# One sweep fewer in the eigenvalue search of a graph network kernel, with the root taken from a straight line

## The chip, the cores and the metric

The kernel runs on one core of a Trainium2 chip. The metric is the device time of one execution in microseconds (us). Five engines work side by side: TensorE (PE, matrix products), VectorE (DVE), ScalarE (ACT), GpSimd (POOL) and SyncE (SP, which only starts transfers here). They meet through semaphores.

## The reference

Four graph layers are applied to `x` (16 batches, 512 nodes, 128 features), each followed by `x = layernorm(x + layer(x))`. Cut to what matters here:

```python
# layer 0: two graph convolutions, then for p = 1..4 an LSTM over windows of p nodes
h = relu(einsum('ts,bsh->bth', adj, x @ Wg0 + bg0))
h = relu(einsum('ts,bsh->bth', adj, h @ Wg1 + bg1))
for p in range(1, 5):
    wins = h[:, :nw * p, :].reshape(Bv * nw, p, Hd)
    h = h.at[:, idx, :].set(lstm_last(Wih[p-1], Whh[p-1], bih[p-1], bhh[p-1], wins))
# layer 2: needs the eigenvectors of the 512 x 512 normalised Laplacian of the graph
L_norm = d_inv_sqrt[:, None] * (diag(deg) - A) * d_inv_sqrt[None, :]
_, U = eigh(L_norm)
```

The eigenvalues depend on `adj` alone, layer 0 on `x`, `adj` and its weights; so the two can run at the same time, and the kernel does that.

## The kernel before, in words

The program is a row of stages. `laplacian` and `tridiagonal` reduce the matrix to a diagonal and an off-diagonal. `eigenvalues_and_recurrence`, the stage that is changed, finds the 512 eigenvalues on DVE while PE, ACT and POOL compute layer 0 as background. `add_turned` and `layer_norm` follow, then the eigenvectors, layers 1 to 3 and the output.

**The search.** DVE holds 60 trial values (`L = C * CUTS`, 4 eigenvalues by 15 cuts) on each of 128 partitions. One *sweep* runs a three-term recurrence over the tridiagonal matrix from both of its ends at once (`H` = 256 rows each way) and counts how many eigenvalues lie below each trial value. The first sweep lays one grid over the whole spectrum; each of the following `ROUNDS` = 3 sweeps divides the bracket of each eigenvalue by 16. The three run in a hardware loop on DVE (L1202), the rows of a sweep are unrolled. At the end the bracket's middle is taken (L1216, L1217).

**The block.** A sweep is cut into 32 *blocks* of 8 rows, 128 blocks in all (`BLOCKS`, L735). In each block DVE writes 8 rows of polynomial values into one of two `poly` buffers (L1144, L1152) and rescales the last two by a power of two, `size` (L1149 to L1163). ACT then takes the signs (L1050, the *sign step*) into one of two `sign` buffers, PE adds neighbouring signs (L951, L952), ACT takes the absolute value (L1056, the *abs step*), and PE adds that to `total` (L961). After 32 blocks DVE waits for `total` (L1182, L1183), joins the two halves (`meet`, L1171 to L1181) and counts. After the first sweep there is a further step in which DVE and PE assign grid points to eigenvalues (`passed`, L1196, and L942).

**The background.** PE's part of layer 0 is a list of pieces, each with a planned cost: 10 pieces that turn weights; the convolutions, 16 rounds of four pieces (L869, L879 with L880, L888, L898); and the gates of the LSTMs, `recurrent_units`, in four groups by window length *s*: 48 gates at s = 1 (one product each, L914), and for s = 2, 3, 4 gates of the first time step (L914) and of later ones (L914 and L919). In block j, between L952 and L961, PE works through a *share*: pieces until the cost spent reaches the total (602.3) times (j+1)/(BLOCKS-2) (L954). Four PSUM banks (`ring`) take the results, so a gate waits until the gate four places ahead has been read. ACT reads the pieces of block j's share after the sign step of block j+1 (L1052); for an LSTM unit it then also computes a `tanh` (`squash`, L1022) between two POOL products, `cell` and `state` or `h` (L1075 to L1093). Each engine goes through its list in order.

So three chains are linked block by block: DVE may end block j+1 only when ACT has taken the signs of block j (`poly_free`), ACT takes signs only into a buffer that PE has finished with (`sign_free`), and PE ends its share only when ACT has emptied the banks.

## Time and profile before

| what | value |
|---|---|
| median of 3 runs | 4454.74 us (4454.61 to 4456.65) |
| profiled execution, first to last instruction (its own time; no other is listed for it) | 4459.5 us |
| DVE busy, share of the span | 3543.7 us, 79% |
| PE busy, share of the span | 3280.6 us, 74% |
| ACT, POOL busy | 1487.5 us, 954.0 us |

The changed stage lies between 2341.0 and 3372.2 us of that span, 23% of it. In the profile an engine's busy time is the sum of its instructions; `idle before` names what ended the idle time in front of an instruction. PE's matrix products are pipelined and their ends are modelled, so the distance from one start to the next says more than a duration.

### The profile page before, as it was taken

Reading aid. Unit: us, or ns where it says so; the run is one execution under the profiler, and the core shown is the slowest. Engines: PE = TensorE matmul, PEld = TensorE weight load, DVE = VectorE, ACT = ScalarE, POOL = GpSimd, SP = SyncE. Lnnn points to the kernel's source line nnn. Section 1 sums busy time; section 2 is a strip of 40 time slices with the busy share of each in tenths; the row PEclk is TensorE's granted clock in tenths of the full one; section 3 lists DMA queues with packets and bytes.
Section 4 is the critical chain, followed back from the end, with each engine's and each line's share of the span. In section 5 each row is a group of like instructions: output and inputs, shape, how many; then the busy total and the mean of one; then the engine's idle time right before and its main releaser. Section 6 shows DMA issues by size and latency. Waiting matters only on the chain. (4 is left out here: it accounts for less than half of the span.)

```text
span 4459.5 us, 78862 instructions
## 1 busy us (share of the span) xinstructions
PE 3280.6 (74%) x21600; PEld 2313.2 (52%) x21600; DVE 3543.7 (79%) x21227; ACT 1487.5 (33%) x5242; POOL 954.0 (21%) x3459
## 2 busy tenths in 40 slices
PE   4777776666666666677777878677893899979986
PEld 4676675555556656666663333233222466644643
DVE  6888888888887777777779999999997899422366
ACT  2333333333333333333323436444442111160504
POOL 2232232233333333322220014322330000000000
PEclk9955555555555555555558989899996899969976
DMA  2000000000000000000000000000000000000001
GB/s 77 2 2 2 2 2 2 2 1 2 2 1 1 1 1 1 1 1 1 1 1 1 1 1 1 1 1 1 1 1 0 1 1 1 1 1 0 1 0 38
DMA packets 14203, 17.75 MB, mean 4 GB/s; under 512 B 407, under 2 KB 10046, under 8 KB 13758
## 3 DMA queue, kind: packets, MB, share of 16 engines
q1 hardware_dynamic: 13758, 12.67, 1.0%
q8 instruction: 175, 2.87, 0.3%
q14 instruction: 270, 2.21, 0.2%
HBM read 8.47 MB, written 4.19 MB: 3 GB/s over the span
## 5 line engine op out<-in xcount | busy, mean ns | idle before, releaser
L623 PE MATMUL totals<-pp_sum,ones 128*128 128x2 f32 x768 | 225.4, 363 | 393.3 <-DVE pp_sum L429 393.3
L1144 DVE SCALAR_TENSOR_TENSOR lanes<-lanes,rows,poly 128x60 f32<-128x60 f32 x2048 | 481.4, 281 | 7.8
L1152 DVE SCALAR_TENSOR_TENSOR poly<-poly,off,lanes 128x60 f32<-128x60 f32 x2048 | 476.5, 269 | 0.0
L584 PEld LDWEIGHTS product<-x_parts,A_parts 128*128 128x128 bf16 x11136 | 426.2, 111 | 56.0 <-DVE A_parts L356 42.8
L584 PE MATMUL product<-x_parts,A_parts 128*128 128x3 bf16 x11136 | 401.1, 167 | 43.0 <-DVE A_parts L356 41.8
L543 POOL TENSOR_SCALAR x_scaled<-vwv,sc 128x4 f32<-128x4 f32 (+3 forms) x510 | 177.5, 348 | 1105.2 <-DVE corr_ae L414 514.1
L623 PEld LDWEIGHTS totals<-pp_sum,ones 128*128 128x128 f32 x768 | 192.3, 311 | 426.1 <-DVE pp_sum L429 426.1
L674 ACT ACTIVATE vwv<-v,sc 128x8 f32<-128x8 f32 (+3 forms) x510 | 152.2, 299 | 620.8 <-DVE sc L409 620.8
L914 PE MATMUL gate_ps<-h_sb,u 128*128 128x512 f32 (+1 forms) x504 | 324.1, 754 | 18.5 <-ACT gate L1032 18.5
L573 PE MATMUL coef<-x_on_pairs_sum,ones 128*128 128x4 f32 (+30 forms) x988 | 306.9, 404 | 41.1 <-ACT x_on_pairs_sum L687 23.9
L577 PE MATMUL row_e<-vwv,first 128*128 128x2 f32 (+28 forms) x924 | 282.5, 396 | 0.0
L573 PEld LDWEIGHTS coef<-x_on_pairs_sum,ones 128*128 128x128 f32 x988 | 247.6, 311 | 62.8 <-ACT x_on_pairs_sum L687 35.1
L1050 ACT ACTIVATE signs<-poly 128x1080 bf16<-128x1080 f32 x128 | 141.1, 1102 | 403.6 <-ACTq L65 403.6
L577 PEld LDWEIGHTS row_e<-vwv,first 128*128 128x128 f32 x924 | 251.9, 332 | 0.0
L683 ACT CAST x_parts<-vwv 128x4 bf16<-128x4 f32 (+2 forms) x384 | 77.4, 202 | 485.6 <-DVE vwv L460 485.6
L562 PE MATMUL totals<-xx_sum,ones 128*128 128x2 f32 x512 | 148.0, 359 | 122.3 <-DVE xx_sum L469 89.3
L687 ACT ACTIVATE x_on_pairs_sum<-vwv,first 128x4 f32<-128x4 f32 (+1 forms) x494 | 147.0, 298 | 264.5 <-DVE vwv L472 264.5
L951 PE MATMUL both_signs<-signs,identb 128*128 128x480 bf16 x256 | 102.0, 398 | 164.8 <-PEq L65 164.7
L562 PEld LDWEIGHTS totals<-xx_sum,ones 128*128 128x128 f32 x512 | 128.0, 309 | 157.6 <-DVE xx_sum L469 119.9
L565 PE MATMUL change<-vwv 128*128 128x2 f32 x764 | 201.6, 357 | 9.0 <-DVE sc L463 8.2
L565 PEld LDWEIGHTS change<-vwv 128*128 128x128 f32 x764 | 182.5, 318 | 29.1 <-issue 9.7
L386 DVE RECIPROCAL sc<-root 128x1 f32<-128x1 f32 x510 | 83.1, 163 | 133.5 <-ACT root L671 127.7
(514 smaller groups left out, 8424.1 us busy)
## 6 DMA issues: line engine op xcount, KB each, us to landing
out_dram<-x_sb SPq DMA_DIRECT2D x4, 1024.0 KB, 7.0
adj_sb<-adj_dram SPq DMA_DIRECT2D x1, 1024.0 KB, 5.7
alpha<-L_gnn_alpha_train_dram SPq DMA_DIRECT2D x1, 256.0 KB
w<-L_gnn_Wg_dram SPq DMA_DIRECT2D x2, 64.0 KB
w<-L_gnn_W_dram SPq DMA_DIRECT2D x2, 64.0 KB
edge_row<-L_gnn_src_dram SPq DMA_DIRECT2D x1, 128.0 KB
edge_row<-L_gnn_dst_dram SPq DMA_DIRECT2D x1, 128.0 KB
x_sb<-x_dram SPq DMA_DIRECT2D x4, 0.5 KB, 10.5
```

Source lines behind the costliest of these rows:

```text
L543: link(pool.tensor_scalar(x_scaled[:, c0:C], x, tau, inv_nb, ALU.mult, ALU.mult))
L562: pe.matmul(norm_of(n), k.ones[:], xx_sum[:], start=True, stop=True).then_inc(norm_ready, 1)
L565: last = pe.matmul(norm_of(n), vwv[:, c, j % 2, 1:2].broadcast_to([P, P]), vwv[:, c, j % 2, 1:3], start=(c == c0), stop=(c == C - 1))
L573: pe.matmul(coef[:, 0:used], k.ones[:], on_pairs_sum[:, 0:used], start=True, stop=True).then_inc(coef_ready, 1)
L577: pe.matmul(row_e[:, 0:2 * count].rearrange("p (j t) -> p j t", t=2), first[:, c, row:row + 1].broadcast_to([P, P]), vwv[:, c, 2:2 + count ...
L584: last = pe.matmul(product[:, r, 0:PARTS], parts[:, i, c, r * P:(r + 1) * P], x_parts[:, c, :], start=(c == c0 and i == 0), stop=(c == C - ...
L623: pe.matmul(totals[:, 0:2], k.ones[:], pp_sum[:], start=True, stop=True).then_inc(dot_ready, 1)
L674: act.activation(vwv[:, c0:C, 2 + j, 0:3:2], v[:, c0:C].unsqueeze(2).broadcast_to([P, n, 2]), ACT.Copy, scale=tau).then_inc(vt_ready, 1)
L687: act.activation(on_pairs_sum[:, 2 * j + 2:2 * j + 2 + 2 * new].rearrange("p (j t) -> p j t", t=2), vwv[:, c, 3 + j - new:3 + j, 1:3], ACT ...
L914: last = pe.matmul(here.rearrange("p (b w) -> p b w", w=u.nw), wih_t[:, w + g, :], windows(u), start=True, stop=(u.t == 0))
L1144: pair(dve.scalar_tensor_tensor(out=term[:, way, :], in0=flat, scalar=rows[:, way, row:row + 1], in1=poly[:, b, way, s + 1, :], op0=ALU.su ...
L1152: pair(dve.scalar_tensor_tensor(out=poly[:, b, way, s + 2, :], in0=poly[:, b, way, s, :], scalar=off2[:, way, row:row + 1], in1=term[:, wa ...
```

## The change

`ROUNDS` goes from 3 to 2, so there are 96 blocks in place of 128. The hardware loop becomes two written-out rounds, `refine`. The first still divides by 16. The last one puts its 15 cuts at both ends and at 13 places inside the bracket (14 parts), keeps the polynomial's value at each cut (`value`) and the sum of the scale exponents (`scales`, one addition in each of its 32 blocks), picks the two cuts round the sign change, brings their values to one scale and takes the root of the straight line between them. ACT gets a loop that empties the banks of a sweep's last share before the next sweep begins. The shares of the background are cut by the same rule from 96 blocks.

```diff
-ROUNDS = 3
+ROUNDS = 2
...
                 act.activation(agree[:], both[:, :, 0:BLOCK * L], ACT.Abs).then_inc(agree_full, 1)
+                while j % (H // BLOCK) == H // BLOCK - 1 and pieces < shares[j]:
+                    pieces += next(work)
...
-            def sweep():
+            def sweep(scaled=False):
...
+                if scaled:
+                    link(dve.memset(scales[:], 0.0))
...
                         take(dve, poly_free)
+                        if scaled:
+                            pair.start(dve.tensor_tensor(scales[:], scales[:], size[:], ALU.add))
                         pair.now(dve.tensor_tensor(poly[:, 1 - b, :, 0:2, :], newest,
...
+                if scaled:
+                    link(dve.tensor_copy(value[:], m[0]))
...
-            with dve.Fori(0, ROUNDS) as _:
-                link(dve.tensor_scalar(width[:], width[:], 1.0 / (CUTS + 1), None, ALU.mult))
-                link(dve.tensor_scalar(steps[:], k.iota[:, 1:CUTS + 1], width[:], None, ALU.mult))
+            def refine(first, pieces):
+
+                link(dve.tensor_scalar(width[:], width[:], 1.0 / pieces, None, ALU.mult))
+                link(dve.tensor_scalar(steps[:], k.iota[:, first:first + CUTS], width[:], None, ALU.mult))
...
-                sweep()
+                sweep(scaled=(first == 0))
...
+            for _ in range(ROUNDS - 1):
+                refine(1, CUTS + 1)
                 link(dve.scalar_tensor_tensor(out=k.lam[:], in0=moved[:], scalar=width[:], in1=k.lam[:],
                                               op0=ALU.mult, op1=ALU.add))
-                link.restart()
-
-            link(dve.tensor_scalar(width[:], width[:], 0.5, None, ALU.mult))
-            link(dve.tensor_scalar(k.lam[:], k.lam[:], width[:], None, ALU.add))
+
+            refine(0, CUTS - 1)
+            whole_scale = fewer[:].rearrange("p g j -> p (g j)")
+            link(dve.tensor_tensor(whole_scale, scales[:, 0, :], scales[:, 1, :], ALU.add))
...
+            for i, of in enumerate((at_cuts, fewer[:])):
+                for side in range(2):
+                    link(dve.tensor_tensor(picked[:, :, 0:CUTS - 1], of[:, :, side:side + CUTS - 1], chosen[:, :, 0:CUTS - 1],
+                                           ALU.mult))
+                    link(dve.tensor_reduce(ends[:, 2 * i + side, :], picked[:, :, 0:CUTS - 1], AX.X, ALU.add))
...
+            link(dve.reciprocal(part_way, gap))
...
+            link(dve.scalar_tensor_tensor(out=k.lam[:], in0=moved[:], scalar=width[:], in1=k.lam[:],
+                                          op0=ALU.mult, op1=ALU.add))
```

Between the last sweep's count and the end of the stage DVE gets 27 instructions more (all small, 4 to 60 elements a partition) and loses the two that took the middle.

PE at the end of the first sweep, before: the last block's share is a convolution piece, and the `passed` products follow.

```order
L951 MATMUL both_signs<-signs,identb 128x480
L952 MATMUL both_signs<-signs,identb 128x480
L879 MATMUL gate_ps<-adj_sb,w 128x512
L880 MATMUL gate_ps<-rowsum,rows 128x512
L961 MATMUL total<-agree,identb 128x480 x2
L938 MATMUL lanes<-zero,identb 128x4
```

The same place on PE after the change (L922 is the gate product, L914 before; L959, L960 and L969 were L951, L952 and L961):

```order
L959 MATMUL both_signs<-signs,identb 128x480
L960 MATMUL both_signs<-signs,identb 128x480
L922 MATMUL gate_ps<-h_sb,u 128x512 x7
L969 MATMUL total<-agree,identb 128x480 x2
L946 MATMUL lanes<-zero,identb 128x4
```

The convolutions are over by then, and the share is seven gates of the s = 1 group; before, such shares came after the first sweep and held five or six.

ACT at the same place after the change, from the sign step of the first sweep's last block on (L1058 sign step, L1064 abs step, L1040 reads a gate, L1030 is the `tanh`):

```order
L1058 ACTIVATE signs<-poly 128x1080
L1040 ACTIVATE gate<-gate_ps,gate_bias 128x512 x3
L1030 ACTIVATE squashed<-cell 128x512
L1040 ACTIVATE gate<-gate_ps,gate_bias 128x512 x3
L1030 ACTIVATE squashed<-cell 128x512
L1040 ACTIVATE gate<-gate_ps,gate_bias 128x512
L1064 ACTIVATE agree<-both_signs 128x960
L1040 ACTIVATE gate<-gate_ps,gate_bias 128x512 x2
```

Before, two reads of convolution results stood between sign and abs step there:

```order
L1050 ACTIVATE signs<-poly 128x1080
L1017 ACTIVATE h_sb<-gate_ps 128x512
L998 COPY adj_sb<-gate_ps 128x512
L1056 ACTIVATE agree<-both_signs 128x960
L1050 ACTIVATE signs<-poly 128x1080
```

What moved: seven gate reads with two or three `tanh` between them now stand ahead of the abs step, and the share's own reads follow that step instead of waiting for the next sweep's first sign step.

DVE at the end of a sweep's last block, before:

```order
L1152 SCALAR_TENSOR_TENSOR poly<-poly,off,lanes 128x60
L1156 TENSOR_TENSOR size<-size 128x120
L1152 SCALAR_TENSOR_TENSOR poly<-poly,off,lanes 128x60
L1158 TENSOR_SCALAR size<-size 128x120
L1163 TENSOR_TENSOR poly<-poly,size 128x2x120
```

and in the last sweep after the change:

```order
L1168 TENSOR_TENSOR size<-size 128x120
L1164 SCALAR_TENSOR_TENSOR poly<-poly,off,lanes 128x60
L1170 TENSOR_SCALAR size<-size 128x120
L1176 TENSOR_TENSOR scales<-scales,size 128x120
L1177 TENSOR_TENSOR poly<-poly,size 128x2x120
```

One addition, L1176, stands ahead of the rescaling in each of the 32 blocks.

## Rows read from the trace of the kernel before

**Rows 1.** Windows: length, then busy (count) of PE, PEld, DVE, ACT, POOL; clock.

```profile
2341.01:2350.09 9.08, 0.25 (x1) 0.10 (x1) 7.77 (x23) 0.00 (x0) 0.00 (x0) 0.50 0.00 0
2350.09:2584.99 234.90, 197.78 (x610) 90.00 (x610) 224.87 (x1154) 99.22 (x128) 16.73 (x14) 0.91 0.00 1
2584.99:2610.68 25.69, 22.94 (x261) 13.53 (x259) 20.94 (x82) 2.71 (x4) 0.00 (x0) 0.66 0.00 1
2610.68:2861.09 250.41, 192.81 (x500) 79.78 (x501) 240.38 (x1154) 146.73 (x201) 95.12 (x75) 0.91 0.00 1
2861.09:2873.83 12.74, 5.97 (x18) 2.21 (x16) 8.26 (x23) 2.75 (x4) 3.90 (x3) 0.83 0.01 2
2873.83:3111.12 237.29, 167.00 (x466) 78.67 (x466) 227.27 (x1155) 112.69 (x168) 67.72 (x73) 0.89 0.00 1
3111.12:3123.61 12.49, 6.17 (x19) 2.94 (x19) 7.28 (x23) 2.51 (x4) 2.75 (x3) 0.94 0.01 3
3123.61:3364.58 240.97, 203.66 (x422) 64.74 (x422) 230.96 (x1154) 114.13 (x149) 78.45 (x64) 0.95 0.00 1
3364.58:3372.18 7.60, 2.71 (x6) 0.57 (x6) 5.10 (x22) 2.06 (x3) 1.28 (x1) 0.50 0.00 1
```

**Rows 2.** DVE in the stage by line: count, busy us, mean ns, idle before.

```profile
L1163 DVE TENSOR_TENSOR poly<-poly,size 128x240 f32<-128x240 f32 x128 | 56.9, 444 | 31.3 <-DVEq L65 31.3
...
L1156 DVE TENSOR_TENSOR size<-size 128x120 int32<-128x120 int32 x128 | 36.9, 288 | 0.0
```

**Rows 3.** Timeline of DVE: start, duration, instruction, idle time in front of it.

```profile
2591.76 0.66 DVE L1183 TENSOR_REDUCE count<-total 128x60 f32<-128x480 f32 x1 [3.10 <-DVEq L65]
...
2868.92 0.22 DVE L1209 TENSOR_TENSOR fewer<-count,need 128x60 f32<-128x60 f32 x1
2869.17 0.22 DVE L1211 TENSOR_REDUCE moved<-fewer 128x4 f32<-128x60 f32 x1
...
2872.95 0.15 DVE L1203 TENSOR_SCALAR width<-width 128x1 f32<-128x1 f32 x1 [3.30 <-issue]
```

**Rows 4.** Waits of PE in the stage: total us, times, longest.

```profile
PE both_signs L951 <- PEq L65: 164.7, 83, 13.4
```

**Rows 5.** Timeline of ACT, then PE: sign step and check of the third block.

```profile
2372.11 1.10 ACT L1050 ACTIVATE signs<-poly 128x1080 bf16<-128x1080 f32 x1 [0.81 <-ACTq L65]
...
2382.49 0.37 PE L951 MATMUL both_signs<-signs,identb 128*128 128x480 bf16 x1
```

**Rows 6.** Timeline of PE: one round of the convolutions, in two blocks.

```profile
2564.62 3.59 PE L898 MATMUL gate_ps<-adj_t,neg 128*128 128x512 f32 x8
2568.06 3.60 PE L869 MATMUL gate_ps<-adj_t,x_sb 128*128 128x512 f32 x8
2571.49 0.57 PE L961 MATMUL total<-agree,identb 128*128 128x480 bf16 x2
...
2572.71 1.02 PE L879 MATMUL gate_ps<-adj_sb,w 128*128 128x512 f32 x2
...
2575.70 0.57 PE L961 MATMUL total<-agree,identb 128*128 128x480 bf16 x2
```

**Rows 7.** Timeline of ACT, then PE, at s = 1: a six-gate block and its neighbour.

```profile
2704.21 1.09 ACT L1050 ACTIVATE signs<-poly 128x1080 bf16<-128x1080 f32 x1
...
2711.84 0.95 ACT L1056 ACTIVATE agree<-both_signs 128x960 bf16<-128x960 f32 x1
2712.69 1.09 ACT L1050 ACTIVATE signs<-poly 128x1080 bf16<-128x1080 f32 x1
...
2709.20 3.60 PE L914 MATMUL gate_ps<-h_sb,u 128*128 128x512 f32 x8
2657.97 2.07 PE L914 MATMUL gate_ps<-h_sb,u 128*128 128x512 f32 x2 [4.94 <-ACT gate L1032]
```

**Rows 8.** Timeline of PE at s = 4: two gates of a later time step.

```profile
3221.74 1.96 PE L914 MATMUL gate_ps<-h_sb,u 128*128 128x512 f32 x2
...
3224.40 1.96 PE L914 MATMUL gate_ps<-h_sb,u 128*128 128x512 f32 x2
```

30 lines of the change are left out of this document (29 added, 1 removed).

## The prediction

> **What bounds the kernel now.** I read the windows cut at the sweeps first. In the changed stage DVE is busy 224.87 of 234.90 us of the first sweep and much the same share of the other three [rows 1]; the 10 us left over is the same in each sweep, and the one place where DVE could wait for ACT, ahead of the rescaling L1163, shows 31.3 / 128 = 0.24 us a block, a handshake [rows 2]. So DVE never stood waiting for the background, and its pace of 234.9 / 32 = 7.34 us a block sets the end. The other thing to see there: POOL is busy 16.7, 95.1, 67.7 and 78.5 us in the four sweeps, and the sweeps take 234.9, 250.4, 237.3 and 241.0 us. In the first sweep, where POOL hardly runs, there is no excess; the excess of the rest is 15.5 + 2.4 + 6.1 = 24.0 us, and it sits in DVE's busy time, 240.38 us in the second sweep against 224.87 in the first for the same 1154 instructions: they get longer while POOL runs [rows 1]. Between sweeps stand 25.7, 12.7 and 12.5 us, of which 3.1 us is the wait for `total` after the first sweep and 3.3 us an idle time ahead of the loop's first instruction that no engine ended [rows 1, 3].
>
> Second, PE's waits: it waited 164.7 us in 83 waits for a block's signs [rows 4]. That is all the room that the background has, 164.7 / 128 = 1.29 us a block.
>
> **What the change takes away.** One sweep of DVE, at the undisturbed price 234.9 us, and one gap, 12.7 us [rows 1]. The hardware loop's idle time of 3.3 us, left once in the changed program's single gap between refining sweeps, goes too, since the rounds are written out [rows 3]; both ends for it: 0 and 3.3, and I take 3.3, because the first sweep is written out in the same way and has no such idle time.
>
> **What it adds on DVE.** Thirty-two additions of 128x120. The nearest row is L1156, of the same shape, 288 ns [rows 2], and 32 x 0.288 = 9.2 us is the upper end. Neighbours overlap, since none waits for the one before it: 1154 instructions in 234.9 us are 0.204 us each [rows 1], and 32 x 0.204 = 6.5, which I take because the addition is started without a wait. If it ran wholly beside its neighbours it would cost 0. Behind the count stand 27 instructions more and two fewer: 25 at the distance of the two starts 2868.92 and 2869.17, 0.25 us [rows 3], is 6.3 us, all on the path, since nothing else is left to hide them.
>
> **DVE's own time after.** 9.1 (set-up) + 3 x 234.9 + 24.0 (the excess) + 25.7 + (12.7 - 3.3) + 7.6 + 6.5 + 6.3 = 793.3 us, against 1031.2 for the nine windows [rows 1]: 238 us less. The excess I keep whole: it falls in the sweeps in which POOL is busy, and POOL's work is not cut. If it went with the number of DVE instructions it would be a quarter, 6 us, smaller; that end goes into the range.
>
> A rule of the Trainium skill bears on that. GPSIMD Engine Reference, section Specifications, says that GpSimd shares its SBUF interfaces with VectorE and that the contention is with VectorE instructions in a 2-port mode or with two SBUF inputs. By it the excess follows POOL's time, and the added addition, with two SBUF inputs, is exposed as well. The trace agrees only in part: 95.1 us of POOL cost 15.5 us, 78.5 us only 6.1 [rows 1]. By the rule taken in proportion to POOL time the sum would stay at 793; without it, 787.
>
> **What the background does with fewer blocks.** The same 602.3 us of planned cost is cut from 94 blocks in place of 126: 6.41 a block, not 4.78. This is the term I weigh most. PE's fixed part of a block is the distance from L961 to the first piece of the next, 2572.71 - 2571.49 = 1.22 us [rows 6]. How late PE may be: DVE ends block j+1 only after the signs of block j, ACT takes these after the abs step of block j-1, which ends some 2.2 us after PE begins that block's check (1.2 and 0.95), and the sign step takes 1.1 us [rows 5 to 7]; so PE's check may start 2 x 7.3 - 2.2 - 1.1 = 11.3 us after its sign step before DVE is held. Stage by stage:
>
> Start. The third block's check already began 2382.49 - 2372.11 = 10.4 us after the sign step [rows 5]: turning weights waits for ACT, which must first see the next signs. After the change the first two shares take one convolution piece more, 3.43 us [rows 6]. Its check begins near 2386, 14 late; the room is gone.
>
> Convolutions. A round takes 3.44 + 3.43 + (2575.70 - 2572.71 = 2.99) = 9.86 us of PE [rows 6]. A block of 6.41 of a planned 10.1 holds 0.634 of it: 6.25 + 1.22 = 7.47 us, against 7.34 of DVE. So PE catches up nothing. Blocks 2 to 25 hold 16 x 9.86 less two pieces of 3.43, 151 us, and 24 x 1.22 = 29; with 2 us for one block that holds two pieces of a chain (an estimate from POOL's 16.7 us for its 14 instructions there, 1.2 us [rows 1], and a copy), block 26 begins at 2386 + 182 = 2568. It has the last piece, 3.43, a wait for ACT of about a microsecond, one gate of 3.60 / 4 = 0.90 [rows 7] and 1.22: 2574.5.
>
> Gates at s = 1. Here ACT sets the pace. A block with six gates ran from sign step to sign step in 2712.69 - 2704.21 = 8.48 us; the abs step is the last 0.85 of it and the sign step the first 1.2, so six gates, with the `tanh` that each three wait for, took 6.4 [rows 7], 3.2 for three. Seven take 7.5, and a block 9.5. Blocks 27 to 30 end at 2574.5 + 4 x 9.5 = 2612.5. Block 31, the sweep's last, has seven as well: four of the share before are still to be read (4.3 us), the abs step (0.95), three reads of its own to free banks (3.2), a last product and the sum (1.5): `total` is there near 2622.5, 31 us after 2591.6 of now [rows 3]. With the 4.5 us of excess that those five blocks no longer show (DVE is waiting anyway), **the first sweep costs 26.5 us net**. Bounds: 0, if the room were larger than I hold, and 36, if each of the five blocks waits another 2 us. I take the worked value, since both rates come from rows of the same products.
>
> Second sweep. It begins with PE on time and with 12 gates of s = 1, which eat up to 5 us of the room; the s = 2 gates and half of s = 3 follow. PE is busy 167.0 us of the third sweep, the one with s = 3 gates [rows 1]; a third more background, 4/3 x (167 - 32 x 1.22) + 39, is 209, under 237. No cost; bound 5.
>
> Third sweep, s = 4. Two gates start 3224.40 - 3221.74 = 2.66 us apart [rows 8]. 48 of them are 127.7 us, 12 of the first time step at two thirds of that 21.4; in 21 blocks of 1.22 these make 175; two blocks without a share follow, 3 us each (an estimate: 1.22, the abs step of 0.95 and a handshake on either side). From the sweep's start: 7.2 to the first sign step, nine blocks at 7.5, one late start of 1.3, 175, 6: 257, and 3 us for waits at the four changes between first and later time steps: 260. DVE alone would be there after 234.9 + 6.5 + 7 of excess + 5.1 of `meet` and wait: 253.5. **Six and a half us more.** Bounds 0 and 12.
>
> Where 1.2 GHz would be granted to PE, these would double; the granted clock is a mean of 0.91 to 0.95 in the sweeps [rows 1], and PE waits less after the change, so I take the pieces at the price of rows with PE busy.
>
> **Sum.** 793.3 + 26.5 + 6.5 = 826.3, 205 us less than 1031.2. The rows are of an execution of 4459.5 us from first to last instruction, 0.1% over the median of the runs; the difference carries over as it stands: 4454.7 - 205 = 4249.7, rounded **4249 us**. Its own range, from the bounds: 4230 to 4270.
>
> **Rivals.**
> 1. *DVE keeps the pace everywhere.* 4454.7 - 238 = 4217 us, 4211 with the smaller excess. For it: PE's 165 us of waits [rows 4] and ACT busy 146.7 of 250.4 us at most [rows 1]. Against it: those waits lie where they don't help; at the start and at s = 1 there are none to spare [rows 5, 7]. A rule of the Trainium skill speaks for it: Trace Analysis, section Identifying the Most-Contended Engine, judges TensorE by the busy share of its weight loads and not by matmul busy time. By that rule, with 78.67 of 237.29 us in weight loads [rows 1], PE has two thirds free and the time is this rival's; the trace agrees for the sweep named, and not for the starts in rows 6, which follow one another without a gap. Chance 0.15.
> 2. *The chain of ACT and POOL paces all LSTM blocks, not only those of s = 1.* Then the 60 blocks of s = 2 to 4 take 9.5 in place of some 7.6 us: 4249 + 114 = 4363. For it: every unit has the same chain. Against it: later units have four gates of two products each, so PE, not the chain, is longer. Chance 0.07, with half ways in it.
> 3. *Slower than before: the full banks.* PE stands still in a share until ACT has read a bank, and ACT reads only after the next signs; one such wait was 4.94 us [rows 7]. If each of 94 blocks paid it, 464 us would be added: 4713. It turns the sign from 205 / 94 = 2.2 us a block on. Only shares of more than four gates can wait so, and these are some fifteen blocks. Chance 0.01.
>
> That the sweep isn't removed is excluded by the order of the instructions: 96 sign steps stand there.
>
> **How the numbers follow.** The forecast has 0.75, the rivals 0.15, 0.07 and 0.01, the rest (0.02) lies between forecast and the second. The range reaches down to the first rival's time and 6 us over the forecast's own upper end: 4212 to 4276, which leaves out about 0.17. A measurement of this kernel can tell some 0.2%, 9 us, from no change; all cases but the third lie far below. Faster 0.98, same 0.01, slower 0.01.
>
> **What would show it.** In the new profile the first sweep should last about 270 us from its first `memset` to the count, with DVE idle ahead of L1177 (the rescaling, L1163 before) by several us a block from about the fifth block on and by some 2 us a block at s = 1, and a wait for `total` of well over 10 us. The second sweep should show no such waits, the third some in its last twenty blocks. The gap between the refining sweeps should be near 9.4 us, the tail from the last count near 9. I am wrong if DVE's idle time ahead of L1177 stays at 0.24 us throughout (rival 1), if it is there in the second sweep as well (rival 2), or if a new sweep costs more because its instructions come late: then idle time that nothing ended stands inside the written-out rounds.

## The result and the profile after

Measured: 4272.19 us, median of 4 runs (4270.02 to 4273.36), against 4455.69 us of the kernel before, measured beside it. The ratio is 0.9588 with a 95% interval of 0.9577 to 0.9599: 183.5 us less. The forecast was 4249 (205 less). The profiled execution takes 4271.5 us from first to last instruction.

The same windows as in [rows 1], of the kernel after (start and end, length, then busy time and count of PE, PEld, DVE, ACT, POOL, then the clock); the row of the set-up, 9.08 us as before, is left out, and each count of the eigenvalues begins a window of its own:

```profile
2352.30:2600.11 247.81, 229.19 (x721) 106.18 (x721) 236.31 (x1155) 119.69 (x163) 34.88 (x28) 0.96 0.00 1
2600.11:2618.50 18.39, 15.39 (x42) 6.03 (x39) 6.14 (x15) 14.58 (x23) 12.39 (x10) 1.00 0.00 1
2618.50:2639.19 20.69, 16.28 (x242) 11.09 (x242) 19.60 (x67) 1.78 (x3) 2.71 (x3) 0.53 0.01 2
2639.19:2895.44 256.25, 213.84 (x555) 92.78 (x556) 246.22 (x1155) 146.69 (x215) 112.53 (x100) 0.90 0.00 1
2895.44:2903.80 8.36, 8.17 (x27) 4.00 (x25) 3.89 (x16) 4.60 (x9) 3.58 (x4) 1.00 0.00 0
2903.80:2906.94 3.14, 0.36 (x1) 0.10 (x1) 2.58 (x9) 0.84 (x2) 0.90 (x1) 0.96 0.01 3
2906.94:3170.44 263.50, 237.01 (x518) 84.74 (x518) 253.40 (x1188) 130.24 (x179) 100.20 (x87) 0.96 0.00 1
3170.44:3175.34 4.90, 2.72 (x6) 0.56 (x6) 3.38 (x17) 1.86 (x3) 0.84 (x1) 0.50 0.01 2
3175.34:3182.82 7.48, 0.00 (x0) 0.00 (x0) 6.33 (x31) 0.00 (x0) 0.43 (x1) 0.50 0.00 0
```

With the set-up this is 839.6 us, against 1031.2 before and 826.3 forecast. What to see: no sweep is near 234.9 us any more. DVE executes the same 1155 instructions in each, but is busy with them for 236.3 and 246.2 us (and for 253.4 with the 33 of the scales), where [rows 1] had 224.9 in an undisturbed sweep.

DVE's waits in the stage (total us, times, longest), and PE's wait for signs:

```profile
DVE poly L1177 <- DVEq L65: 17.1, 64, 1.7
DVE count L1199 <- DVEq L65: 16.8, 3, 11.8
```

```profile
PE both_signs L959 <- PEq L65: 44.2, 14, 10.8
```

DVE was held, that is, stood idle until ACT had taken the signs, once in 96 blocks ahead of the rescaling L1177 (1.71 us, in the fifth block); the rest is the handshake of 0.24. It waited for `total` 11.77, 3.99 and 1.01 us. PE's spare time, 164.7 us in [rows 4], is down to 44.2.

So DVE was hardly ever seen waiting, and yet was late. The lines at the end of a block, where DVE prepares the scale and applies it (count, busy us, mean ns, idle before), show where:

```profile
L1177 DVE TENSOR_TENSOR poly<-poly,size 128x240 f32<-128x240 f32 x96 | 50.7, 528 | 17.1 <-DVEq L65 17.1
L1161 DVE TENSOR_SCALAR size<-poly 128x240 int32<-128x240 int32 x96 | 41.8, 435 | 0.0
L1168 DVE TENSOR_TENSOR size<-size 128x120 int32<-128x120 int32 x96 | 41.2, 429 | 0.0
L1170 DVE TENSOR_SCALAR size<-size 128x120 int32<-128x120 int32 x96 | 31.2, 325 | 0.0
...
L1176 DVE TENSOR_TENSOR scales<-scales,size 128x120 f32<-128x120 f32 x32 | 11.0, 343 | 7.8 <-DVEq L65 7.8
```

L1168 took 288 ns on average before and the rescaling 444 [rows 2]; now they take 429 and 528. L1161 and L1170 were these two lines before:

```profile
L1149 DVE TENSOR_SCALAR size<-poly 128x240 int32<-128x240 int32 x128 | 47.2, 369 | 0.0
L1158 DVE TENSOR_SCALAR size<-size 128x120 int32<-128x120 int32 x128 | 32.8, 256 | 0.0
```

The four do a block's exponent work: the mask L1161 takes the exponents out, L1168 the larger of two, L1170 turns that into a scale, and the rescaling applies it. The two recurrence lines, L1156 and L1164, which have an operand in PSUM (`lanes`), stay at 280 and 268 ns. One block of the third sweep, on the timeline of DVE (start, duration, instruction):

```profile
3028.11 0.47 DVE L1156 SCALAR_TENSOR_TENSOR lanes<-lanes,rows,poly 128x60 f32<-128x60 f32 x2
3028.49 1.21 DVE L1161 TENSOR_SCALAR size<-poly 128x240 int32<-128x240 int32 x1
3029.62 0.27 DVE L1164 SCALAR_TENSOR_TENSOR poly<-poly,off,lanes 128x60 f32<-128x60 f32 x1
3029.81 1.15 DVE L1168 TENSOR_TENSOR size<-size 128x120 int32<-128x120 int32 x1
3030.89 0.26 DVE L1164 SCALAR_TENSOR_TENSOR poly<-poly,off,lanes 128x60 f32<-128x60 f32 x1
3031.08 1.20 DVE L1170 TENSOR_SCALAR size<-size 128x120 int32<-128x120 int32 x1
```

and the same time on POOL, the three products of an LSTM unit:

```profile
3028.27 1.29 POOL L1101 TENSOR_TENSOR neg<-gate 128x512 f32<-128x512 f32 x1 [7.14 <-ACT gate L1040]
3029.52 1.31 POOL L1102 TENSOR_TENSOR cell<-gate,cell 128x512 f32<-128x512 f32 x1
3030.91 1.29 POOL L1103 TENSOR_TENSOR cell<-cell,neg 128x512 f32<-128x512 f32 x1
```

Each of DVE's three instructions ends 0.08 to 0.14 us after one POOL product (3029.70 after 3029.56, 3030.96 after 3030.83, 3032.28 after 3032.20), as if it had waited it out. L1164 between them, with its PSUM operand, takes 0.27 and 0.26 us, as ever.

It is the same in the whole trace. Of the 416 instructions of the four kinds and of L1176, 78 took more than 1.1 times the shortest of their kind (76 of them among the 384 of the four). Each of the 78 began while a POOL product ran and ended 0.07 to 0.27 us after the end of one; together they lost 55.0 us against the median of their kind. In the kernel before it was 41 of 512, with the same limits, and 24.1 us.

### The profile page after: what moved, and what is told of

It reads as the page before. It is cut to its first block and busy times, and to the rows that moved or that the text cites. A ratio compares the mean times of both kernels' runs of the same rounds, so it can differ in the third digit from the quotient of the medians.

```text
span 4271.5 us, 76949 instructions
## 1 busy us (share of the span) xinstructions
PE 3207.1 (75%) x21407; PEld 2286.6 (54%) x21407; DVE 3353.0 (78%) x20108; ACT 1424.9 (33%) x5178; POOL 951.0 (22%) x3459
## 5 line engine op out<-in xcount | busy, mean ns | idle before, releaser
L1156 DVE SCALAR_TENSOR_TENSOR lanes<-lanes,rows,poly 128x60 f32<-128x60 f32 x1536 | 360.9, 280 | 5.9
L1164 DVE SCALAR_TENSOR_TENSOR poly<-poly,off,lanes 128x60 f32<-128x60 f32 x1536 | 356.4, 268 | 0.0
L922 PE MATMUL gate_ps<-h_sb,u 128*128 128x512 f32 (+1 forms) x504 | 317.2, 737 | 30.0 <-ACT gate L1040 29.3
L573 PE MATMUL coef<-x_on_pairs_sum,ones 128*128 128x4 f32 (+30 forms) x988 | 307.0, 404 | 40.8 <-ACT x_on_pairs_sum L687 23.7
L460 DVE SCALAR_TENSOR_TENSOR vwv<-x_scaled,totals,y_scaled 128x4 f32<-128x4 f32 (+3 forms) x510 | 115.9, 227 | 82.0 <-PE totals L623 45.7
L1523 DVE SCALAR_TENSOR_TENSOR piv<-rec,neg,piv 128x4 f32<-128x4 f32 x1022 | 178.9, 217 | 0.0
## 6 DMA issues: line engine op xcount, KB each, us to landing
alpha<-L_gnn_alpha_train_dram SPq DMA_DIRECT2D x1, 256.0 KB
```

Source lines behind the costliest of these rows:

```text
L573: pe.matmul(coef[:, 0:used], k.ones[:], on_pairs_sum[:, 0:used], start=True, stop=True).then_inc(coef_ready, 1)
L922: last = pe.matmul(here.rearrange("p (b w) -> p b w", w=u.nw), wih_t[:, w + g, :], windows(u), start=True, stop=(u.t == 0))
L1156: pair(dve.scalar_tensor_tensor(out=term[:, way, :], in0=flat, scalar=rows[:, way, row:row + 1], in1=poly[:, b, way, s + 1, :], op0=ALU.su ...
L1164: pair(dve.scalar_tensor_tensor(out=poly[:, b, way, s + 2, :], in0=poly[:, b, way, s, :], scalar=off2[:, way, row:row + 1], in1=term[:, wa ...
L1523: pair(dve.scalar_tensor_tensor(out=piv[:, row + 1, way, :], in0=rec[:, way, :], scalar=sq[:, row + 1, way:way + 1], in1=piv[:, row + 1, w ...
```

## The experiments

**Theory A**: a DVE instruction with all its operands in SBUF waits out a running POOL product, and more of them now meet one, because the denser background moves POOL's products to the ends of the blocks. **Theory B**: the denser traffic of PE and ACT slows DVE. A second question is the background: does it set the end of the first sweep, as the prediction had it, and of the third?

The table sums up the traces: the stretch from a sweep's first `memset` to its count, and the stage from its first DVE instruction to DVE's first of the next stage; each kernel is described below it. All that lies outside the stage is the same code, and in the profiled executions of these kernels it takes between 3421.8 and 3431.8 us, so the stage is the sharper measure. But each stage is read from one execution, while the times are medians: the one read for the absolute reduction, 4249.0 us, was 6.7 us faster than its kernel's median.

| kernel | first | second | third | stage | time of the runs |
|---|---|---|---|---|---|
| after | 266.2 | 264.6 | 268.4 | 841.3 | 4272.2 |
| POOL's work small | 256.0 | 243.2 | 260.0 | 800.2 | 4224.0 |
| exponents in PSUM | 272.9 | 263.5 | 271.1 | 849.7 | 4282.0 |
| exponents mid-block | 263.6 | 274.5 | 268.2 | 848.5 | 4279.3 |
| scale in PSUM | 266.6 | 259.0 | 266.3 | 833.9 | 4262.7 |
| absolute reduction | 263.4 | 251.9 | 262.5 | 820.3 | 4255.7 |
| last block free | 265.9 | 261.3 | 269.9 | 836.8 | 4261.0 |
| planned costs | 251.2 | 277.6 | 260.0 | 831.2 | 4261.5 |
| middle root | 267.1 | 262.4 | 264.0 | 830.3 | 4256.5 |
| all but costs | 269.6 | 249.1 | 261.8 | 820.6 | 4243.9 |
| all with costs | 252.7 | 266.2 | 249.8 | 808.9 | 4238.2 |

### POOL's work made small, after the change and before it

Each of POOL's products and additions for layer 0 works on 4 columns, not 512; the rest of them is left out, and POOL fills `cell` and `state` once at the start:

```diff
-                here = mixed[:, b % 2, :].rearrange("p (c d) -> p c d", d=D)
+                here = mixed[:, b % 2, 0:4]
...
-                ig, fg, gg, og = (gate[:, u.slot, g, 0:u.size] for g in range(4))
-                c, ab = cell[:, u.slot, 0:u.size], part[:, u.slot, 0:u.size]
+                ig, fg, gg, og = (gate[:, u.slot, g, 0:4] for g in range(4))
+                c, ab = cell[:, u.slot, 0:4], part[:, u.slot, 0:4]
```

> The changed kernel, with each of POOL's products in the changed stage done on 4 columns only (the bias of the convolution, the LSTM cells and states are left out beyond these), all semaphores kept. Theory A (POOL slows DVE): the excess of the three sweeps over 234.9 us of undisturbed DVE, 11.4 + 21.4 + 22.1 = 55 us besides 6.5 us for the additions, goes to under 5 us; in its place DVE is held a little by PE's lag, mostly at the end of the first sweep and in the last twenty blocks, some 10 to 30 us in all; the stage falls from 839.6 to 790 to 815 us. Theory B (the excess comes from ACT's and PE's traffic in denser blocks): the mean durations of the instructions at a block's end stay at 0.43 us for the maximum (0.29 before the change) and the stage stays within 10 us of 839.6.

> The kernel before the change with POOL's products in the stage on 4 columns only, as in the first kernel here (the same parts of layer 0 left out). Theory A (POOL slows DVE): the sweeps come to 235 us each, the 24 us of excess go, and the stage falls from 1031 to about 1006 us. Theory B: it stays at 1025 to 1035.

After the change: 4224.04 us in one run, 48 less, and a stage of 800.2 us, as theory A had it (790 to 815). The lines of DVE are back at their shortest:

```profile
L1178 DVE TENSOR_TENSOR poly<-poly,size 128x240 f32<-128x240 f32 x96 | 39.0, 406 | 18.5 <-DVEq L65 18.5
L1169 DVE TENSOR_TENSOR size<-size 128x120 int32<-128x120 int32 x96 | 26.4, 275 | 0.0
L1162 DVE TENSOR_SCALAR size<-poly 128x240 int32<-128x240 int32 x96 | 26.3, 274 | 0.0
L1171 DVE TENSOR_SCALAR size<-size 128x120 int32<-128x120 int32 x96 | 20.5, 214 | 0.0
...
L1177 DVE TENSOR_TENSOR scales<-scales,size 128x120 f32<-128x120 f32 x32 | 9.1, 284 | 17.6 <-DVEq L65 17.6
```

Against these the kernel after lost (435 - 274) x 96 + (429 - 275) x 96 + (325 - 214) x 96 + (528 - 406) x 96 = 52.6 us, and 2 us in L1176 (343 against 284): 55 us, while PE and ACT worked about as much as before (691.2 and 418.4 us in the three stretches, against 706.3 and 417.7). Theory B falls. The gain of 41 us in the stage is not the price of the lengthening alone: shorter products also shorten the chain of ACT and POOL in the background, and this pair of kernels doesn't separate the two.

The kernel before, with the same edit: 4435.41 us in one run, 23.7 less than the 4459.12 beside it, with a stage of 1008.7 us against 1032.8. Its sweeps two and four, 250.4 and 241.0 us in [rows 1]:

```profile
2613.24:2848.07 234.83, 184.66 (x502) 76.70 (x502) 224.81 (x1154) 143.71 (x201) 14.76 (x75) 0.94 0.00 1
...
3107.02:3341.91 234.89, 202.68 (x422) 65.24 (x422) 224.88 (x1154) 113.96 (x149) 12.19 (x64) 0.95 0.00 1
```

The whole excess of 24 us that the prediction found was POOL's. The same POOL work costs DVE 24 us before the change and 55 after it.

### The background behind the search

PE takes no piece before the last block, so the search runs alone:

```diff
-                while spent < cost * (j + 1) / (BLOCKS - 2):
+                while j >= BLOCKS and spent < cost:
```

> The changed kernel with the whole background (layer 0) behind the search in place of beside it. Both theories A (POOL slows DVE) and B (ACT's and PE's denser traffic slows DVE) expect three undisturbed sweeps: 9.1 + 3 x 234.9 + 6.5 + about 23 + 9.4 + 12 = 765 us up to the eigenvalues, in place of 839.6. The number is the price of the search alone: my forecast of rival 1 (DVE keeps the pace everywhere) put it at 769 without the excess. The background alone then takes 500 to 620 us behind it, and the kernel is 400 to 550 us slower than the changed one.

4791.8 us. The search alone takes 756.6 us from the set-up to the third count and 764.2 to the eigenvalues (765 expected); the sweeps are 234.86, 234.81 and 241.26 us. The last one's 32 additions to `scales` cost 6.4 us, 0.20 each, as forecast. It also shows what hiding layer 0 is worth: about 520 us.

### All exponent work in PSUM

`size2` and `size` move to PSUM (the maximum as a reduction). As `lanes` then holds them too, PE waits for the first `passed` before it clears its part of that bank, here and in the later kernels that put `size` or the scale there:

```diff
+        size2 = lanes[:, 3 * L + C:7 * L + C].bitcast(I32).rearrange("p (w s l) -> p w s l", w=2, s=2)
+        size = lanes[:, L:3 * L].bitcast(I32).rearrange("p (w l) -> p w l", w=2)
...
-                                    pair(dve.tensor_tensor(size[:], size2[:, :, 0, :], size2[:, :, 1, :], ALU.max))
+                                    pair.flush()
+                                    pair.now(dve.tensor_reduce(size, size2.rearrange("p w s l -> p w l s"), AX.X, ALU.max))
```

> The changed kernel with the exponent work at a block's end in PSUM (the masked exponents, their maximum as a reduction, the scale), so that none of DVE's instructions there has two inputs in SBUF or runs from SBUF to SBUF; POOL's work is whole. The reduction of 240 elements and two waits more cost an estimated 0.3 us a block, 29 us in 96 blocks. Theory A (POOL slows DVE where DVE uses SBUF alone): the instructions at the block's end show no long durations (longest within 0.1 us of the median), the 55 us of excess go, DVE is held by PE's lag instead for 10 to 30 us; the kernel comes out at 4240 to 4275 us, against 4272. Theory B (PE's and ACT's traffic): long durations stay, and the kernel is 25 to 35 us slower than 4272.

4282.01 us, ratio 0.9605 (0.9589 to 0.9621), above the 4240 to 4275 expected; the stage is 8.4 us longer than after. The mechanism held: no instruction of a block was lengthened, though 108 of 384 began while a POOL product ran. The gain didn't come: each of the three exponent instructions takes longer by itself (400, 416 and 291 ns, against 274, 275 and 214 with POOL's work small), and the reduction must wait for the row before it. So the first two sweeps take 255.3 and 255.6 us, 8.0 a block where an undisturbed one takes 7.3: 0.64 us a block more, not the 0.3 estimated.

```profile
L1170 DVE TENSOR_REDUCE lanes<-lanes 128x120 int32<-128x240 int32 x96 | 39.9, 416 | 10.8 <-DVE poly L1165 0.5
L1178 DVE TENSOR_TENSOR poly<-poly,lanes 128x240 f32<-128x240 f32 x96 | 38.6, 402 | 15.6 <-DVEq L65 15.6
L1162 DVE TENSOR_SCALAR lanes<-poly 128x240 int32<-128x240 int32 x96 | 38.4, 400 | 0.0
```

### Where the exponent work stands in the block

The three instructions use the fifth row of a block in place of the last:

```diff
-                            if last:
+                            if s == 4:
...
-                                if last and way == 0:
+                                if s == 4 and way == 0:
```

> The three exponent instructions of a block (mask, maximum, inverse) are taken from its fifth row in place of its last; the same instructions, the same POOL work, the same result, since a power of two is exact. In the kernel after, POOL is busy in 0.20 to 0.41 of the last two tenths of a block of the second and third sweeps, but 0.55 to 0.60 in the middle ones; in the first sweep 0.05 in the middle and 0.16 to 0.25 at the end. Theory A (a DVE instruction that has SBUF operands alone waits out the POOL product that runs): the expected wait is POOL's share of that moment times half a product, 0.64 us. Three instructions x 64 blocks x 0.58 x 0.64 = 71 us in the second and third sweeps in place of about 32, and some 9 us less in the first: 4272 + 30 = 4302, up to 4370 if each of the three meets a product of its own. The maxima stay at 1.2 to 1.5 us, the means rise in the later sweeps. Rival (POOL's work costs DVE by its time, wherever DVE's instructions stand, as the prediction had it): no change, 4272.

4279.34 us, ratio 0.9590 (0.9574 to 0.9606), by the ratio the same as after, which is the rival's outcome; the stage is 7.2 us longer where 30 were expected. Direction by sweep as theory A has it for the first two stretches (2.6 us less, 9.9 more), but the third didn't move. The shares of POOL time that I had taken from the kernel after didn't hold here: in this run POOL is busy in 0.32 and 0.28 of the seventh tenth of a block (second and third sweep), not 0.60 and 0.45. With DVE's instructions moved, POOL's products lay elsewhere too, and as many of the four kinds were lengthened as in the kernel after (76 of 384). So the size of the excess can't be computed from another kernel's timeline; that the position counts is supported by the first two stretches, no more.

### Only the finished scale in PSUM

```diff
-                                    pair(dve.tensor_scalar(size[:], size[:], -1.0, float(TOP), ALU.mult, ALU.add))
+                                    pair(dve.tensor_scalar(size, larger[:], -1.0, float(TOP), ALU.mult, ALU.add))
```

with `size` in PSUM and `larger` in SBUF.

> Only the finished scale, the output of the third exponent instruction, lies in PSUM, not in SBUF. Theory A: the rescaling and the addition to scales, which read it, have a PSUM operand and are no longer lengthened (0.12 and 0.06 us a block now, 11.5 + 2 = 13.5 us in all); the third exponent instruction reads SBUF and writes PSUM, and either escapes as well (0.114 x 96 = 11 us) or not. Reading and writing PSUM costs at most 0.07 us a block, 7 us. So 4272 - 13 = 4259 if the third is still hit, 4248 if it escapes, plus 0 to 7. Rival (PSUM operands cost more than the waits, as when all three lay there): 4272 to 4280.

4262.68 us, ratio 0.9556 (0.9540 to 0.9572); the stage 7.3 us less. As the third instruction escaped, 4248 to 4255 was expected: the size was missed, the first stretch didn't shorten at all.

```profile
L1163 DVE TENSOR_SCALAR size<-poly 128x240 int32<-128x240 int32 x96 | 44.6, 465 | 0.0
L1170 DVE TENSOR_TENSOR larger<-size 128x120 int32<-128x120 int32 x96 | 41.6, 433 | 0.0
L1179 DVE TENSOR_TENSOR poly<-poly,lanes 128x240 f32<-128x240 f32 x96 | 38.6, 402 | 19.4 <-DVEq L65 19.4
L1172 DVE TENSOR_SCALAR lanes<-larger 128x120 int32<-128x120 int32 x96 | 26.6, 277 | 0.0
```

This one kernel holds both kinds side by side: the two that stay in SBUF are lengthened as before, to 465 and 433 ns; the one that only writes PSUM and the one that reads a PSUM operand are not (277 and 402, none of the 96 over 0.28 and 0.41 us), though 43 of these 192 began while a POOL product ran. Of the 192 of the other two kinds 56 began so, and 50 were lengthened. That is theory A's rule, instruction by instruction.

### The exponents by an absolute reduction

```diff
-                                pair(dve.tensor_scalar(size2[:], poly[:, b, :, s:s + 2, :].bitcast(I32), EXPONENT, None,
-                                                       ALU.bitwise_and))
+                                pair(dve.tensor_reduce(size[:].bitcast(F32), poly[:, b, :, s:s + 2, :].rearrange("p w s l -> p w l s"),
+                                                       AX.X, ALU.max, apply_absolute_value=True))
...
+                                    pair(dve.tensor_scalar(size[:], size[:], EXPONENT, EXPONENT, ALU.bitwise_and,
+                                                           ALU.bitwise_xor))
```

The maximum and the inverse in two instructions go.

> The mask over two rows and the maximum of the two become one reduction with absolute values, and the inverse is made by two bit operations in one instruction: two exponent instructions a block, not three, and one with two SBUF operands less. Theory A: the lengthening of the two replaced, (0.160 + 0.155) x 96 = 30 us, goes if the reduction is not hit, about half of it if it is; the reduction takes some 0.35 to 0.41 us where two took 0.275 each. 4242 to 4257. Rival (the length of DVE's chain and not its SBUF instructions set the end: PE and ACT pace the sweeps by now): the gain comes back as waits ahead of the rescaling, and the time stays at 4265 to 4272.

4255.68 us, ratio 0.9539 (0.9523 to 0.9555), in the range that theory A gave; the stage 20.9 us less.

```profile
L1175 DVE TENSOR_TENSOR poly<-poly,size 128x240 f32<-128x240 f32 x96 | 49.2, 513 | 18.4 <-DVEq L65 18.4
L1160 DVE TENSOR_REDUCE size<-poly 128x120 f32<-128x240 f32 x96 | 38.4, 400 | 0.0
L1167 DVE TENSOR_SCALAR size<-size 128x120 int32<-128x120 int32 x96 | 38.0, 396 | 0.0
```

The reduction, SBUF to SBUF, is never lengthened (0.39 to 0.41 us in all 96 blocks, 25 of which began it while a POOL product ran); the bit instruction and the rescaling are. The first stretch hardly moves: 263.4 us, with the wait for `total` grown from 11.8 to 13.4.

### Is the first count late because of the last share?

The last block of each sweep has no share:

```diff
-                while spent < cost * (j + 1) / (BLOCKS - 2):
+                ends = H // BLOCK
+                while j % ends < ends - 1 and spent < cost * (j + 1 - (j + 1) // ends) / (BLOCKS - 2 - ROUNDS):
```

> The last block of each sweep gets no share of layer 0, the other blocks 2% more. Theory (the wait for total is the last share's ACT-paced gates, 7.5 us at s = 1): the wait of 11.8 us behind the first sweep falls to about 4, that of 4.0 behind the second to about 1.5, and the kernel takes about 4262 us. Rival (PE is late by then whatever the last share holds, and the 2% come late too): the wait stays near 11 and the time at 4272.

4260.96 us, ratio 0.9550 (0.9534 to 0.9566), but of the 11 us only 4.4 are in the stage, and 3.4 of those in the second stretch. The first wait fell from 11.77 to 9.84 us only, and the first stretch from 266.2 to 265.9: the rival's outcome. ACT's abs step of the last block ended at 2616.4, after seven gates of the share before, which it had begun to read at 2607.9. The gates were late already.

### Planned costs nearer to the distances in the trace

```diff
-        COST_IH = {1: 0.9, 2: 1.2, 3: 1.2, 4: 1.5}
+        COST_IH = {1: 1.15, 2: 1.1, 3: 0.9, 4: 1.8}
+        COST_HH = {1: 0.0, 2: 0.65, 3: 0.55, 4: 0.85}
...
-                        yield 1, 0.9
+                        yield 1, 1.7
...
```

> Only the planned costs of the background's pieces are changed, towards the distances in the trace: a turn of weights 1.7 in place of 0.9, a gate at s = 1 1.15 in place of 0.9, the gates of later windows 1.1 and 1.75 (s = 2; were 1.2 and 2.05), 0.9 and 1.45 (s = 3; 1.2 and 2.05), 1.8 and 2.65 (s = 4; 1.5 and 2.35). The first sweep then holds some 16 gates of s = 1 in place of 35, about 20 us less of background. In the kernel after and in all its variants so far the time from the first memset to the first count was 263 to 267 us, whether DVE's sweep took 238 or 255. Theory (that stretch is paced by the background, the term of 26.5 us in the prediction): it falls to about 250, and the kernel by 15 to 20 us, to 4252 to 4257; the lengthened instructions stay. Rival (the wait behind the first sweep is the sum over total and its own chain, not late gates): the wait stays near 12 us and the time at 4265 to 4272.

4261.52 us, ratio 0.9563 (0.9547 to 0.9579), where 4252 to 4257 was expected; the stage 10.0 us less. From first `memset` to count:

```profile
2352.78:2603.97 251.19, 227.97 (x721) 105.35 (x720) 235.42 (x1170) 118.60 (x158) 29.59 (x24) 0.94 0.00 1
2625.41:2903.05 277.64, 242.74 (x640) 107.03 (x640) 250.65 (x1170) 170.99 (x256) 136.43 (x122) 0.93 0.00 1
2905.76:3165.78 260.02, 232.69 (x504) 81.25 (x504) 248.41 (x1204) 128.03 (x175) 97.47 (x84) 0.95 0.00 1
```

The first stretch fell by 15.0 us with fewer gates in it (ACT's instructions went from 185 to 158), as the theory of a background pace says (250 expected). The third fell by 8.4. But the second, which took the gates over (ACT's instructions in it went from 223 to 256), rose by 13.0, most of it in the wait for `total` (14.5 us, against 4.0). So moving the lateness does not remove it; that the background as a whole lacks room is a reading of these three stretches, not shown by a run. How my prices for the gates of s = 2 and 3 should have been is left open.

### Without the root

The last sweep takes the middle of the bracket; no scales, no kept value, 2 instructions in place of 27.

```diff
-                sweep(scaled=(first == 0))
+                sweep()
...
+            link(dve.tensor_scalar(moved[:], moved[:], -0.5, None, ALU.add))
```

> The kernel after without its root: the last sweep adds up no scales, keeps no value, and the middle of the bracket is taken (2 instructions in place of 27), so the eigenvalues are coarser than the change has them. The tail falls by 25 x 0.25 = 6 us. For the third sweep: if PE paces it (the prediction's 260 us against 253.5 of DVE), the 32 additions of 0.2 us were beside the wait and the sweep stays at 263; the kernel 4266. If DVE paces it, with its instructions lengthened by POOL, it falls by 6.5 us and up to 2 of lengthening, to about 255; the kernel 4258.

4256.47 us, ratio 0.9550 (0.9535 to 0.9566). The third sweep took 257.2 us from first `memset` to `meet` in place of 263.5, so the additions were on the path: DVE paced this sweep. The tail lost 5.5 us for 25 instructions, 0.22 each.

### Nothing left in the blocks that waits for POOL, and then the costs too

The absolute reduction, its bit instruction writing to PSUM, no share in the last blocks; and the same with the planned costs above. Against the kernel with the absolute reduction:

```diff
-                                    pair(dve.tensor_scalar(size[:], size[:], EXPONENT, EXPONENT, ALU.bitwise_and,
+                                    pair(dve.tensor_scalar(inverse, size[:], EXPONENT, EXPONENT, ALU.bitwise_and,
```

> The exponent work as one reduction with absolute values in SBUF, which was never lengthened, and one instruction that writes the scale into PSUM, read there by the rescaling and the addition to scales; no share in a sweep's last block. No instruction at the end of a block is left that waits for POOL. Theory: the stage loses what is left of lengthening in the version with the reduction alone (31.6 us in the three sweeps), but only the second sweep gives it in full, 11 us: the first stays paced by the background (263 to 267 us to the count), the third falls to some 248, where PE and ACT pace it. Kernel about 4238, 18 less than with the reduction alone. Rival (PSUM operands cost what they save): 4250 to 4256.

> Both together: no instruction that waits for POOL, and the planned costs near the measured distances. PE's pieces and fixed parts come to about 580 / 92 + 1.2 = 7.5 us a block with a share, 233 us a sweep, as much as DVE needs (about 232). So each sweep should take 234 to 242 us, the first count come some 245 us after the first memset, and the kernel take about 4218 us. Rival (the background cannot keep up at this density, wherever its shares lie): waits ahead of the rescaling of over 20 us in all, and 4235 or more.

Without the costs: 4243.91 us, ratio 0.9521 (0.9506 to 0.9537). No instruction of a block is lengthened (the few after a sweep, in `meet`, were left as they are and still are), DVE is busy for 232.5, 227.3 and 236.9 us of the three stretches, and the stage is 820.6 us, no shorter than with the reduction alone (820.3). What DVE saved it now waits for:

```profile
L1178 DVE TENSOR_TENSOR poly<-poly,lanes 128x240 f32<-128x240 f32 x96 | 38.6, 402 | 38.9 <-DVEq L65 38.9
L1163 DVE TENSOR_REDUCE size<-poly 128x120 f32<-128x240 f32 x96 | 38.4, 400 | 0.0
L1170 DVE TENSOR_SCALAR lanes<-size 128x120 int32<-128x120 int32 x96 | 27.0, 281 | 0.0
...
L1177 DVE TENSOR_TENSOR scales<-scales,lanes 128x120 f32<-128x120 f32 x32 | 8.9, 280 | 20.6 <-DVEq L65 20.6
```

38.9 us ahead of the rescaling, where the reduction alone has 18.4 and the kernel after 17.1; and 20.6 us ahead of the addition to `scales`, which stands first in the blocks of the third sweep, where these two have 9.3 and 7.8. My expectation erred in its size: the second sweep gave 2.8 us, not 11, and the first took 6.2 more (its share per block is 2% larger too). The time of the runs lies 12 us under the reduction's, but the intervals of the two ratios overlap (0.9506 to 0.9537 and 0.9523 to 0.9555), and the profiled executions, 4246.8 and 4249.0 us, lie close; I don't count it as a gain.

With the costs: **4238.18 us**, ratio 0.9509 (0.9493 to 0.9525), 34 us faster than the changed kernel and the fastest that computes everything. The stage is 808.9. The expected 4218 was missed, by the rival named there: in the second sweep DVE is held in eleven blocks, for 0.6 to 3.7 us each, some 20 us. From here on the background is what holds DVE. Which of PE, ACT and POOL limits it was not separated; PE is busy for 216.1, 220.7 and 230.6 us of sweeps of 238.8, 252.4 and 241.9.

## Why the prediction was right, and where it was not

The time lies in the stated range, and what carries the forecast is right: a sweep and a gap of DVE go, and the denser background takes part of that back. One term failed, DVE's excess, that is, the time by which its instructions last longer than in an undisturbed sweep. The saving is 183.5 us where 205 was forecast, 2 us beyond the forecast's own range (4270). Of the 23 us between 4249 and 4272, 13.3 are in the stage (839.6 against 826.3), 3.6 lie outside it (4271.5 - 839.6 against 4459.5 - 1031.2), and most of the rest is that the profiled execution of before was 4.8 us over the median that I subtracted from.

Within the stage there was some luck. Laid against the terms of the sum, the first count came 24.5 us later than before, where 31 had been worked out, 6.5 us in favour. The second stretch took 264.6 us against 254.2 (234.9, 12.5 of excess, that is 24 less 4.5 and 7 counted in the other sweeps, and 6.8 for `meet` and wait), the third 268.4 against 260. These two cost 18.8 us more than the sum had, and the first stretch hid a third of that.

- **A sweep, a gap, the loop's idle time**: right. A sweep alone costs 234.8 us, and the 3.3 us ahead of the loop's first instruction [rows 3] are gone: after the last instruction of one round, at 2905.80, the next begins at 2906.06.

```profile
2905.80 0.22 DVE L1232 SCALAR_TENSOR_TENSOR lam<-moved,width,lam 128x4 f32<-128x4 f32 x1
2906.06 0.15 DVE L1220 TENSOR_SCALAR width<-width 128x1 f32<-128x1 f32 x1
```

- **The scales and the root**: right, 6.4 us against 6.5, and 7.5 us from the last count to the end where 8.8 was forecast.
- **DVE's excess**: this step failed. I kept it at 24 us because POOL's work is not cut, and my other end was 6 us less. Only its lower side was bounded. It is 55: some 11 in the first sweep, 21.4 and 22.1 in the other two, where the sum had 24 in all. [rows 1] already spoke against a price per POOL time, since 95.1 us of POOL cost 15.5 and 67.7 only 2.4, and I noted the unevenness without asking what the excess depends on instead. It is the number of meetings: 46 of the 512 instructions of the four kinds before began while a POOL product ran, and 85 of the 384 after, while POOL was busy for 27% and 32% of the sweeps. So before they stood mostly in POOL's quiet time, and after less so. POOL's timeline laid against the rescalings, in tenths of a block, shows the same: in the three refining sweeps of before POOL was busy for 0.03 to 0.25 of the ninth tenth and 0.02 to 0.10 of the last; in the two of after for 0.33 to 0.41 and 0.13 to 0.20. The instructions that can be hit stand there. That POOL's products lie later because the larger shares end later is likely, but no run shows it by itself. The rule of the Trainium skill that I weighed (GPSIMD Engine Reference, section Specifications: shared SBUF interfaces, contention with a 2-port mode or two SBUF inputs) names instructions with two SBUF inputs, and here the runs agree: the rescaling took 528 ns with both inputs in SBUF and 402 with one in PSUM. The mask, lengthened as well (465 ns with the scale in PSUM), has one SBUF input; by that rule it would have to run in a 2-port mode, which no trace here shows. Taken in proportion to POOL's time, as I took it, it fails.
- **The first sweep, 26.5 us**: near in size. The 26.5 are 31 less 4.5 of excess, and the count came 24.5 us later than before, 266.2 us after the `memset` (241.7 before). It was wrong in its course: I expected DVE to be held by several us a block from the fifth block on. It was held once, and waited 11.8 us at the end instead, as its own lengthened instructions gave PE the time to catch up. The version in which nothing waits for POOL shows the course that was forecast: holds of 1.3 and 0.6 us in turn through the convolutions, up to 2.7 in the last blocks, and a first count after 269.6 us. That the background sets this stretch is shown by the planned costs: fewer gates, 15 us less; and with the absolute reduction the sweep itself is 6.6 us shorter, its count only 2.9 us earlier. That background is not PE and ACT alone: with POOL's work small the first count came after 256.0 us, and with POOL's work whole and no lengthening after 269.6 (with shares 2% larger).
- **Second sweep, nothing, bound 5**: right, as far as the background goes. DVE waited 3.99 us for `total`, inside the bound, where it had waited 0.17 before:

```profile
2867.85 0.66 DVE L1183 TENSOR_REDUCE count<-total 128x60 f32<-128x480 f32 x1 [0.17 <-DVEq L65]
```

- **Third sweep, 6.5 us by PE**: the floor is right, the reason on the path isn't. I had PE's chain at 260 us. With DVE's lengthening gone the stretch took 260.0 us (POOL's work small) and 261.8 (nothing in the blocks that waits), and there DVE was held in eight of its last eleven blocks, as forecast. In the changed kernel it took 268.4, since DVE with 22 us of excess was later than PE, and was held nowhere; the kernel without the root, 4.4 us faster there, shows it.
- **The sign for rival 1**, idle time of 0.24 us ahead of L1177 throughout, came nearly true, and that rival (4217) did not. By my own sign I should have been wrong; the sign was a bad one. I had looked for a disturbed DVE in its waits, and it was in its busy time. Rivals 2 and 3 didn't come.

## What to carry to other kernels

When the same background is packed into less time, price not only its lateness but where its instructions now fall: an instruction that can collide costs by the moment it stands at, and the collision shows as a longer duration, not as a wait. Compare the minimum, mean and maximum duration of each group of one shape before and after; a mean of 435 over a minimum of 271 ns is a wait in disguise. And when two limits lie within a few per cent of each other, here DVE with its excess and the background, removing one gains only the distance to the other (55 us of lengthening gone with POOL's work whole, 21 us of stage), so both have to be moved.

## What the runs showed of the hardware

A 32-bit `tensor_scalar` with a single SBUF input and an SBUF output waits for POOL as much as the instructions with two SBUF inputs (L1161: 435 ns on average and 1.33 us at most, 274 ns with POOL's work small). With its output in PSUM it doesn't (277 ns), and a reduction from SBUF to SBUF doesn't either (400 ns with POOL's full work, and never above 0.41 us). One collision costs up to the rest of a POOL product of 1.3 us (1.1 us at most in the kernel after), and three in a row are possible, since POOL's next product begins before DVE's next instruction (3029.52 before 3029.81). Why the reduction is spared was not tried.
